# Splitting six row-maximum tiles of an attention prologue into two key halves

## What was changed

The first six max tiles (head 0: four, head 1: two) are each split by key half. For the own half, six `own_tile` matmuls of 512 columns run between the projections (two after unit 4, four between the single tiles of `project_values(2)` and `(3)`) in banks 6 and 7, and six `own_maximum` reductions go to a spare buffer. Ahead of the loop, `max_tile` then computes only the other half for these six, VectorE reduces 512 columns of each, and one `tensor_tensor` per head joins the two halves; GpSimd waits for the join. The last two tiles of head 1 stay as they were. The key loads get a semaphore for each half; values 2 and 3 change banks. The fills ahead of the loop go from 8 + 4x3 + 5 + 4x3 = 37 to 3 + 6x1 + 3 + 1 + 7 = 20, in another bank.

```diff
+        own_maxima = top[:, 0:2, 0:TH]
...
-        AV_BANK = (4, 5, 0, 1)
+        AV_BANK = (4, 5, 1, 0)
...
+        OWN_TILES, OWN_BANK = [(j, q) for j in range(2) for q in range(TH)][0:6], 6
...
-                    .then_inc(k_loaded[j % SLOTS], 16)
+                    .then_inc((own_loaded, other_loaded)[c][j % SLOTS], 16)
...
                 pool.wait_ge(max_read, STEP["tile", j, TH - 1])
+                if j < 2:
+                    pool.wait_ge(joined, j + 1)
...
+            def own_maximum(n):
+                j, q = OWN_TILES[n]
+                dve.wait_ge(own_ready, n + 1)
+                dve.tensor_reduce(own_maxima[:, j, q:q + 1], banks[:, OWN_BANK + n % 2, :], AX.X, ALU.max)\
+                    .then_inc(own_read, 1)
+
+            def other_maximum(j, q):
+                step = STEP["tile", j, q]
+                dve.wait_ge(max_ready, step)
+                dve.tensor_reduce(maxima[:, j, q:q + 1], banks[:, max_bank(step) + 1, :], AX.X, ALU.max)\
+                    .then_inc(max_read, 1)
+
+            def join_halves(j):
+                tiles = slice(0, sum(own == j for own, _ in OWN_TILES))
+                dve.wait_ge(own_read, len(OWN_TILES))
+                dve.wait_ge(max_read, STEP["tile", j, tiles.stop - 1])
+                dve.tensor_tensor(maxima[:, j, tiles], maxima[:, j, tiles], own_maxima[:, j, tiles], ALU.max)\
+                    .then_inc(joined, 1)
+
             unit_rest(4)
+            own_maximum(0)
+            own_maximum(1)
             unit_rest(5)
+            for n in range(2, len(OWN_TILES)):
+                own_maximum(n)
...
-            for q in range(TH):
-                tile_maximum(0, q)
-            for q in range(TH):
+            for j, q in OWN_TILES:
+                other_maximum(j, q)
+                if q == TH - 1:
+                    join_halves(j)
+            join_halves(1)
+            for q in range(OWN_TILES[-1][1] + 1, TH):
                 tile_maximum(1, q)
...
-            FILL_ROWS, FILL_LOADS, FILL_MAXIMA, FILL_TURN, FILL_TAIL = (8, 3), 8, 3, 5, (14, 3, 5)
+            FILL_ROWS, FILL_LOADS, FILL_TURN, FILL_FULL, FILL_TAIL = (8, 3), 3, 3, (1, 7), (14, 3, 5)
...
-            def project_values(n):
+            def project_values(n, tiles=range(2)):
...
-                    pe.wait_ge(rest_done, n + 1)
-                for u in range(2):
+                    pe.wait_ge(rest_done, EARLY_UNITS)
+                for u in tiles:
...
-                mm.then_inc(av_ready, 1)
+                if tiles[-1] == 1:
+                    mm.then_inc(av_ready, 1)
+
+            def own_tile(n):
+                j, q = OWN_TILES[n]
+                slot = j % SLOTS
+                if n < 2:
+                    pe.wait_ge(h3_biased, T)
+                if n >= 2:
+                    pe.wait_ge(own_read, n - 1)
+                if q == 0:
+                    pe.wait_ge(q_loaded[slot], 16 * 2)
+                    pe.wait_ge(own_loaded[slot], 16)
+                rows = group_rows(0, STACK)
+                pe.matmul(banks[:, OWN_BANK + n % 2, :], q_stack[rows, slot, P * q:P * q + P], k_stack[rows, slot, :],
+                          start=True, stop=True).then_inc(own_ready, 1)
...
             project_unit(4)
+            own_tile(0)
+            own_tile(1)
             project_unit(5)
-            project_values(2)
-            project_values(3)
+            for n in range(2, T // 2):
+                for u in range(2):
+                    project_values(n, (u,))
+                    own_tile(2 * n - 2 + u)
...
                 if step <= 2:
-                    pe.wait_ge((av_copied, rest_done)[step - 1], (T // 2, len(UNITS))[step - 1])
+                    pe.wait_ge((av_copied, rest_done)[step - 1], (T // 2 - 1, len(UNITS))[step - 1])
                 else:
                     pe.wait_ge(max_read, step - 2)
-                for g in range(2):
+                if step == len(OWN_TILES) + 1:
+                    pe.wait_ge(av_copied, T // 2)
+                for g in range(1 if (j, q) in OWN_TILES else 0, 2):
...
-            fill(ST + 2, FILL_LOADS)
-            for q in range(TH):
-                max_tile(0, q)
-                fill(ST + 2, FILL_MAXIMA)
-            fill(ST + 2, FILL_TURN)
+            pe.wait_ge(av_copied, 1)
+            fill(ST, FILL_LOADS)
+            for j, q in OWN_TILES:
+                max_tile(j, q)
+                fill(ST, 1)
+            fill(ST, FILL_TURN)
+            pe.wait_ge(own_read, len(OWN_TILES))
             transpose_maxima(0)
-            for q in range(TH):
+            for q in range(OWN_TILES[-1][1] + 1, TH):
                 max_tile(1, q)
-                fill(ST + 2, FILL_MAXIMA)
+                fill(ST, FILL_FULL[q - 2])
```

More of the change, by code:

```diff
@@ L290, in build @@
         q_loaded = [semaphore(f"q_loaded{n}") for n in range(SLOTS)]
-        k_loaded = [semaphore(f"k_loaded{n}") for n in range(SLOTS)]
+        own_loaded, other_loaded = ([semaphore(f"{half}_keys_loaded{n}") for n in range(SLOTS)]
+                                    for half in ("own", "other"))
         shift_loaded = [semaphore(f"shift_loaded{n}") for n in range(SLOTS)]
@@ L294, in build @@
         shift_hi_done, shift_cut = semaphore("shift_hi_done"), semaphore("shift_cut")
+        own_ready, own_read, joined = semaphore("own_ready"), semaphore("own_read"), semaphore("halves_joined")
         maxima_turned, negated_done = semaphore("maxima_turned"), semaphore("negated_done")
@@ L1304, in max_tile @@
                     pe.wait_ge(q_loaded[slot], 16 * 2 * (j // SLOTS + 1))
-                    pe.wait_ge(k_loaded[slot], 16 * C * (j // SLOTS + 1))
+                    pe.wait_ge(own_loaded[slot], 16 * (j // SLOTS + 1))
+                    pe.wait_ge(other_loaded[slot], 16 * (j // SLOTS + 1))
                 if step <= 2:
-                    pe.wait_ge((av_copied, rest_done)[step - 1], (T // 2, len(UNITS))[step - 1])
+                    pe.wait_ge((av_copied, rest_done)[step - 1], (T // 2 - 1, len(UNITS))[step - 1])
                 else:
                     pe.wait_ge(max_read, step - 2)
-                for g in range(2):
+                if step == len(OWN_TILES) + 1:
+                    pe.wait_ge(av_copied, T // 2)
+                for g in range(1 if (j, q) in OWN_TILES else 0, 2):
                     rows = group_rows(g, STACK)
```

## The computation

```python
x = x + _layernorm(_L0_attn_ref(_layernorm(x), ...))        # single-head attention and a three-layer MLP
x = x + _layernorm(_L0_ffn_ref(_layernorm(x), ...))

def _L0_ffn_ref(x, ...):                                    # B=4, S=1024, D=256, H=16 heads, dk=16
    xn = layer_norm(x, g1, b1)
    q, k, v = (xn @ W, split into 16 heads, for W in (Wq, Wk, Wv))
    scores = jnp.einsum('bhqd,bhkd->bhqk', q, k) / np.sqrt(dk)
    attn = jax.nn.softmax(scores, axis=-1)                  # subtracts each query row's maximum over its keys
    o = jnp.einsum('bhqk,bhkd->bhqd', attn, v)
    x = x + o.transpose(0, 2, 1, 3).reshape(B, S, D) @ Wo
    xn2 = layer_norm(x, g2, b2)
    ...                                                     # gate, top 2 of 8 experts, weighted sum
    return x + moe
```

## Baseline

| | before |
|---|---|
| time, median of 3 runs | 311.99 us |
| the profiled execution: its time, and the span of its slowest core (3) | 311.91 us, 310.1 us |
| spans of the 8 cores | 307.2 to 310.1 us |
| mean granted TensorE clock of core 3 | 0.98 of full speed; 1.00 in every stretch read from 146 to 187 us |
| busy share of the span: TensorE, VectorE, ScalarE, GpSimd | 93%, 66%, 58%, 25% |
| chain that ended last, by engine | TensorE 70%, ScalarE 8%, DMA 7%, VectorE 5%, issue 5% |
| max tiles ahead of the loop, on the chain | from 158.30 to 170.28 us |
| TensorE, VectorE busy, 158.3 to 164.6 us | 6.30, 4.90 us |
| the same, 164.6 to 170.2 us | 5.60, 4.46 us |

### Profiler output for the unedited kernel

How to read it: one execution, slowest core, us unless ns; L and a number is a source line. 1 busy time by engine, 2 the same in 40 slices (tenths; PEclk the granted TensorE clock), 3 DMA queues, 4 the chain that set the end, 5 groups by cost and what they waited for, 6 DMA issues and landing times.

```text
span 310.1 us, 6348 instructions; the slowest of 8 cores (307.2 to 310.1 us)
## 1 busy us (share of the span) xinstructions
PE 289.3 (93%) x2477; PEld 219.1 (71%) x2477; DVE 203.9 (66%) x387; ACT 179.8 (58%) x353; POOL 77.5 (25%) x110
## 2 busy tenths in 40 slices
PE   7979969999999999999999999999999999989970
PEld 5867958998998998898865455555555556668970
DVE  4675645415417578579347888988988843756476
ACT  1527859719937617603520887887787787234540
POOL 3040400470393022514110122221011010211452
PEclk9997979999999999999999999999999999999996
DMA  6930064000000100000690355655655400000001
GB/s 172 285 122 0 1 227 134 14 2 0 0 2 0 36 0 0 3 1 2 81 120 4 41 69 67 78 70 63 79 70 65 61 4 2 1 0 2 0 2 68
DMA packets 11263, 15.11 MB, mean 49 GB/s; under 512 B 1889, under 2 KB 7137, under 8 KB 11234
## 3 DMA queue, kind: packets, MB, share of 16 engines
q1 hardware_dynamic: 11232, 14.70, 26.0%
q10 hardware_dynamic: 2, 0.00, 0.0%
HBM read 7.75 MB, written 0.52 MB: 27 GB/s over the span
## 4 chain that ended last, share of the span: by engine, by line
PE 70%; ACT 8%; DMA 7%; DVE 5%; issue 5%; SPq 3%; POOL 0%; ACTq 0%; POOLq 0%
PE banks L107 16%; PE banks L109 15%; PE banks L108 15%; DMA q_stack<-squares 7%; PE banks L1328 5%; PE banks L1245 4%; PE banks L1340 4%; ACT probs L669 3%; PE banks L1312 3%; SPq L386 3%; PE banks L1194 2%; ACT f L544 1%; PE banks L1200 1%; ACT squares L675 1%; PE banks L1093 1%
## 5 line engine op out<-in xcount | busy, mean ns | idle before, releaser
L915 DVE TENSOR_REDUCE maxima<-banks 128x1 f32<-128x1024 f32 x64 | 78.1, 1224 | 14.3 <-PE banks L1312 13.0
L669 ACT ACTIVATE probs<-banks 128x512 f32<-128x512 f32 x128 | 69.3, 595 | 23.6 <-PE banks L1328 23.6
L1340 PE MATMUL banks<-probs,vh 128*32 128x128 f32 x1024 | 41.0, 278 | 0.4 <-ACT o_out L683 0.4
L1340 PEld LDWEIGHTS banks<-probs,vh 128*32 128x32 f32 x1024 | 24.3, 109 | 21.2 <-issue 13.9
L740 DVE TENSOR_TENSOR wide_lo<-f,wide_hi 128x512 fp32r<-128x512 f32 x32 | 24.1, 760 | 22.6 <-ACT wide_hi L537 22.6
L1328 PE MATMUL banks<-q_stack,k_stack 50*128 50x512 f32 x128 | 32.8, 496 | 2.1 <-DMA q_stack<-squares 0.8
L1312 PE MATMUL banks<-k_stack,q_stack 48*128 48x512 f32 x128 | 27.9, 423 | 0.0
L544 ACT ACTIVATE f<-banks,columns 128x512 f32<-128x512 f32 x20 | 14.0, 698 | 22.3 <-PE banks L109 15.2
L1328 PEld LDWEIGHTS banks<-q_stack,k_stack 50*128 50x128 f32 x128 | 12.5, 183 | 13.9 <-DMA q_stack<-squares 4.7
L537 ACT ACTIVATE wide_hi<-f 128x512 fp32r<-128x512 f32 x32 | 20.2, 632 | 1.0
L1245 PE MATMUL banks<-wqk_hi 128*128 128x512 f32 x70 | 19.8, 413 | 0.0
(11 more groups left out here) (220 smaller groups left out, 683.7 us busy)
## 6 DMA issues: line engine op xcount, KB each, us to landing
q_stack<-queries SPq DMA_DIRECT2D x32, 96.0 KB, 3.1
k_stack<-own_keys SPq DMA_DIRECT2D x16, 96.0 KB, 3.4
k_stack<-other_keys SPq DMA_DIRECT2D x16, 96.0 KB, 3.7
x_in<-in_x SPq DMA_DIRECT2D x4, 256.0 KB, 4.8
w_raw<-in_W2T SPq DMA_DIRECT2D x1, 1024.0 KB, 8.2
w_raw<-in_W3T SPq DMA_DIRECT2D x1, 1024.0 KB, 10.6
xT_raw<-in_U SPq DMA_DIRECT2D x1, 1024.0 KB, 8.5
qk<-in_U SPq DMA_DIRECT2D x1, 1024.0 KB, 5.4
```

What stands on the lines that cost most here:

```text
L669: act.activation(probs[:, n % RING, :], banks[:, ST + n % ST_BANKS, :], ACT.Exp).then_inc(exp_done, 1)
L915: dve.tensor_reduce(maxima[:, j % 2, q:q + 1], banks[:, max_bank(step):max_bank(step) + 2, :], AX.XY, ALU.max).then_inc(max_read, 1)
L1340: mm = pe.matmul(banks[VW * u:VW * u + VW, PV, 0:QUARTER], vh[:, j % 2, key_tile(s), :], probs[:, (T * j + s) % RING, QUARTER * u:QUARTER ...
```

## On the chip

The kernel now needs 4.9% more time.

The changed kernel takes 327.15 us (median), against 311.94 us for the kernel before beside it: ratio 1.0487, 95% interval 1.047 to 1.0504, 15.2 us slower. The profiled execution took 327.13 us; its slowest core, core 5, has a span of 325.3 us.

The account below looks back on a forecast made before the run. VectorE and TensorE were taken as matched ahead of the loop, TensorE waiting for VectorE's maxima. Starting the loop at 166.4 instead of 170.28, 3.9 us earlier, less a few tenths for late key loads, gave 308.4 us, between 307.1 and 310.9.

Parts of the forecast that it names:

- The clock stays at 1.00; a fall was a rival at 0.03: Ahead of and in the head loop: rival had TensorE's clock at half for a head, about 313.3 us; chance 0.03.
- Five fills fewer ahead of the first tile: On TensorE ahead of the first half tile: gives back 1.15 of the 1.84 us that the fills took.
- VectorE sets the pace of the eight maxima: Ahead of the head loop: eight maxima of 1.31 us each on VectorE, 5.24 us for each head; TensorE's last tile waits.
- Half maxima of 0.70 us: On VectorE ahead of the loop: six maxima shrink from 1024 to 512 columns, 0.70 us each.
- Six own matmuls cost TensorE 1.3 us: On TensorE, moved ahead of the max tiles: six own matmuls at 0.215 us each, 1.3 us.
- The loop starts 3.9 us earlier: Head loop's start: at 166.4 us instead of 170.28, 3.9 us earlier.
- The prediction's terms up to the shift: Head 0: maxima joined near 162.0, cutting, turning and negating 1.6, shift 0.67 issue and 1.76 DMA; lands near 166.3 us.
- The loop's period does not hang on the maxima: In the head loop: period goes through exponentials and the shift's DMA, so the gain should stay to the end.

## Review

### Why the prediction was wrong

The main cause of the 15.2 us is TensorE's granted clock. The change left a single matmul and a single fill (a matmul that nobody reads) in every 0.85 us, six times in a row, and in or just behind that stretch the clock fell from 1.00 to 0.50 (2.4 to 1.2 GHz) on seven of eight cores. Two cores then ran the first heads of the loop at half clock, up to 203.9 and 210.6 us, and their loops took 105.2 and 107.7 us instead of 93.2: the slowest core sets the time. With the own half's matmul issued again beside each half tile, at the same pitch, no core fell and the kernel took 312.85 us; with a second fill after each half tile it took 312.97 us. Neither was faster than the kernel before, so the forecast gain was missing too, for the reasons below.

Point by point:

- *The clock stays at 1.00; a fall was a rival at 0.03, priced as one head's worth, 5 us.* This is the step that failed and made the time. The mechanism was named, but its chance and its size were wrong. It was judged by short waits. But TensorE's busy row, in which the ends of matmuls are modelled, is full in that stretch, although a fill that takes 0.23 us among other fills takes 0.43 between half tiles there. The instruction count shows what was lost: 15 matmuls from 157.5 to 163.0 us on core 5, where the kernel before had 22 on its slowest core, 3. After the stretch stand TensorE's busy time and, in brackets, its instructions, core 5 first:

```profile
157.50:163.00 5.50, 5.50 (x15) 2.49 (x14) 4.18 (x7) 0.78 (x2) 1.76 (x5) 0.99 0.58 80
157.50:163.00 5.50, 5.50 (x22) 2.84 (x21) 3.88 (x4) 0.12 (x1) 1.42 (x2) 1.00 0.91 114
```

The fall was also priced as one head, while on two cores the clock stayed at half up to 203.9 and 210.6 us in the loop: it cost 12.0 and 14.5 us there.
- *Five fills fewer ahead of the first tile give 1.15 us back.* They gave 0.95 us: three took 0.89 us, eight had taken 1.84. Fills were counted as padding alone, but with half tiles those taken out between the tiles were what the clock lacked: with eight ahead of the first half tile again, six of eight cores still fell, and with a second fill after each half tile none did. The Trainium skill (TensorE: Matmul & The Clock Gate, "What's actually happening") says that the gate follows how busy the array has recently been, with two clock levels; on the levels the trace agrees, with 1.00 and 0.50 and mixed values only where a stretch spans a change. The Trainium skill (TensorE: Matmul & The Clock Gate, "A second HAM failure mode: psum-queue depth-cycling") lays such swings of the clock in another kernel to small idle times between groups of matmuls. Here idle times alone do not decide: with the same pitch and the same full busy row, a second matmul in other rows of the array kept the clock at 1.00.
- *VectorE sets the pace of the eight maxima, 1.31 us each.* Wrong. That 1.31 us came from a merged row, 5.24 us for four, with waits inside: a single maximum took 1.22 us, and 0.11 us of waiting for TensorE stood ahead of each of the last three. The fills set the pace: with one fill in place of three, and nothing else changed, the four maxima of head 0 took 4.62 us and the kernel 311.14 us, against 311.92 for the kernel before beside it.
- *Half maxima of 0.70 us.* Right: 0.69 us each.
- *Six own matmuls cost TensorE 1.3 us.* Mis-sized. The 0.215 us for each was half of a pair's 0.43 us, but the two of a pair run side by side, and a single one takes 0.42 us. Four of them stand alone between value tiles, which then repeat every 1.33 us; six value matmuls at 0.12 us are 0.72 of that, so an own tile costs 0.61 us. The first two cost 0.77 us together, which makes 3.2 us in all. The weight load behind an own tile (PEld) starts only 0.42 us after that tile's start, where within a unit it starts together with the matmul ahead. Rows of the timeline of core 2 after the change (L1332 is the own tile, the last column the idle time ahead):

```profile
149.53 0.39 PE L108 MATMUL banks<-kT_lo,wqk_hi 128*128 128x512 f32 x1
149.53 0.19 PEld L109 LDWEIGHTS banks<-kT_hi,wqk_lo 128*128 128x128 f32 x1
...
153.05 0.18 PEld L1332 LDWEIGHTS banks<-k_stack,q_stack 48*128 48x128 f32 x1
153.05 0.49 PE L1332 MATMUL banks<-k_stack,q_stack 48*128 48x512 f32 x1
...
153.47 0.19 PEld L107 LDWEIGHTS banks<-wv_hi,kT_hi 128*128 128x128 f32 x1 [0.24 <-issue]
...
154.37 0.49 PE L1332 MATMUL banks<-k_stack,q_stack 48*128 48x512 f32 x1
```

- *The loop starts 3.9 us earlier.* Even at full clock it starts only 0.7 us earlier: on the one core that kept its clock the stage ahead of the loop, from VectorE's first remainder of `own_keys` to the first transposed scores, took 29.0 us instead of 29.7. The own tiles took 1.9 us more than was summed and the fills gave 0.2 us less, so TensorE reached the first half tile some 2.2 us later than the first tile before, not 0.15. A pitch of 0.85 us, set by TensorE, in place of VectorE's 0.70 took back most of the rest. The prediction's terms up to the shift (162.0, 1.6, 0.67 and 1.76) also add up to 166.0 and not to 166.3, which changes nothing in this. With the clock held by the repeated matmul the stage was 29.0 to 29.3 us on all eight cores.
- *The loop's period does not hang on the maxima, so a gain stays.* Right where the clock is up: the loop is 93.0 to 93.8 us on every such core in every run.

What stays open: why cores 1, 3, 4, 6 and 7 came back to full clock by the first head and cores 0 and 5 did not, though they ran the same instructions. Core 7 fell at 162.9 us, as core 5 did, and ran the same matmuls up to 0.15 us ahead of it, and its clock was up at 169.7 us; in another execution core 2, which kept its clock in this one, was the only late core. With fills added ahead of the half tiles and behind them all six fallen cores came back before the loop and the kernel took 316.77 us, which suggests that denser work ahead of the loop helps; what decides between two cores was not isolated. Nor was it separated whether the repeated matmul held the clock by its number or by the rows that it uses.

### What to carry to other kernels

Before unread matmuls, or a matmul that runs beside another at no cost in time, are taken out, count the matmuls that are left in the stretch and look at the granted clock of every core afterwards; the busy share of TensorE does not show the difference. Where the clock might fall, ask how the next stage runs at half of it, since a stage that TensorE then fills may not bring it back: here some 5 us of sparse work cost 15 us. And split a merged row before calling its engine the limit: taking two of the three fills from each whole tile brought the kernel to 311.14 us, while halving six maxima, with the clock held, brought it to 312.39 us at best.

### What the runs showed of the hardware that was not expected

- A 48-row matmul alone and a pair of them in two groups of rows take the same 0.42 to 0.43 us, but with the pairs the clock held on eight of eight cores and with the single ones it fell on seven.
- The fall is not the same on all cores of one execution, nor is the return: seven fell between 161 and 164 us, and they came back between 166.9 and 210.6 us.
- A second, short fall sits behind the loop, right after the matmuls of the gate, on some cores: the rest of the span, from the last transposed scores, is then 48.2 us instead of 46.7. Before, two of eight cores had it, with the own half's matmul repeated all eight, so a stage ahead of the loop that is 0.6 us shorter ended in a time 0.9 us longer; why it comes on one core and not on another was not isolated. Core 0 with the repeated matmul (TensorE's busy time and instructions stand first, the granted clock third from the end):

```profile
272.00:274.00 2.00, 1.73 (x13) 1.26 (x11) 0.58 (x1) 1.91 (x4) 0.00 (x0) 1.00 0.00 0
276.00:278.00 2.00, 2.00 (x6) 1.61 (x5) 0.44 (x4) 0.50 (x1) 0.00 (x0) 0.50 0.00 0
280.00:282.00 2.00, 2.00 (x16) 1.87 (x15) 1.25 (x3) 0.67 (x2) 0.00 (x0) 1.00 0.00 0
```
